# Eleven waits fewer in VectorE's combine loop, and two projection instructions on VectorE instead of GpSimd

## What was changed

In combine, eleven `wait_free` calls of VectorE's body go. Each asked for something that another wait of the same body, directly or through other engines' waits, already ensures. VectorE's computing instructions and their order stay as they are. In project, the addition of EPS to the variances (`pj_ve`) and the copy of the finished statistics into `stat` are now VectorE's; GpSimd keeps the power and the scatters.

```diff
@@ project, VectorE
                             nc.vector.bn_aggr(mv[st.s][:, n, :], bn[st.s][:, n, :]).then_inc(mv_done, 1)
+                        st.wait(dve, mv_done, T)
+                        st.wait_free(dve, pow_done)
+                        nc.vector.tensor_scalar(ve[st.s][:], mv[st.s][:, :, 1], EPS, None, ALU.add).then_inc(ve_done, 1)
                     mid = st.back(3)
...
                                                        in1=mr[st.s][:, :, 0], op0=ALU.mult, op1=ALU.mult
                                                        ).then_inc(mr_done, 1)
+                        st.wait(dve, mr_done)
+                        nc.vector.tensor_copy(K.stat_at(st.j), mr[st.s][:].rearrange("p t a -> p (t a)")
+                                              ).then_inc(stat_done, 1)
@@ project, GpSimd
                     if st.valid():
-                        st.wait(pool, mv_done, T)
-                        nc.gpsimd.tensor_scalar(ve[st.s][:], mv[st.s][:, :, 1], EPS, None, ALU.add).then_inc(ve_done, 1)
                         st.wait_free(pool, mr_done)
...
                                                 ).then_inc(pow_done, 1)
-                    kept = st.back(1)
-                    if kept.valid():
-                        kept.wait(pool, mr_done)
-                        nc.gpsimd.tensor_copy(K.stat_at(kept.j), mr[kept.s][:].rearrange("p t a -> p (t a)")
-                                              ).then_inc(stat_done, 1)
@@ combine, VectorE (one line of context each)
                         st.wait_dma(dve, agg_in, HT)
-                        st.wait_free(dve, S["ge"])
...
                         d.wait(dve, S["F"])
-                        d.wait_free(dve, S["y"], slots=4)
-                        d.wait_free(dve, S["xm"], HT, slots=4)
...
                         st.wait(dve, S["Th"])
-                        st.wait_free(dve, S["q"])
...
                     if d.valid():
-                        d.wait_free(dve, S["ve"])
...
                         d.wait(dve, S["mv"], HT)
-                        d.wait_free(dve, S["rs"])
                         nc.vector.tensor_scalar(ve[d.s][:], mv[d.s][:, :, 1], EPS, None, ALU.add).then_inc(S["ve"], 1)
-                        d.wait_free(dve, S["mb"])
...
                         a.wait(dve, S["gb"])
-                        a.wait_free(dve, S["db"], HT)
...
                         m.wait(dve, S["Mh"])
-                        m.wait_free(dve, S["Y"])
...
                         a.wait(dve, S["rn"])
-                        a.wait_free(dve, S["N"])
...
                         b.wait(dve, S["Oh"])
-                        b.wait_free(dve, S["F"])
```

## The program it belongs to

```python
xn = _layernorm(x)                                   # (x - mean) / sqrt(var + 1e-5)
x = x + _L0_gnn_ref(xn, edge_attr_64, edge_index, ...) + _L0_mix_ref(xn[None], ...)[0]
x = x + _L0_ffn_ref(_layernorm(x)[None], ffn_weight, ffn_bias)[0]
# _L0_mix_ref: q, k = elu(.)+1; out = (q @ sum(k v^T)) / (q . sum(k) + 1e-6); out @ wo + bo
# _L0_gnn_ref: softmax over the edges of a node, then beta * x_r + (1 - beta) * out, beta a sigmoid gate
```

## The kernel as it stood

| what | before |
|---|---|
| median of 3 runs | 3422.37 us (3422.02 to 3422.45) |
| the profiled execution: time, span | 3420.85 us, 3419.1 us |
| busy: PE, DVE, ACT, POOL | 88%, 86%, 58%, 70% of the span |
| project, 60 to 640 us: PE, DVE, ACT, POOL busy | 491, 467, 359, 454 us of 580 |
| combine, 1950 to 3350 us: PE, DVE, ACT, POOL busy | 1306, 1284, 1125, 1053 us of 1400 |
| instruction-fetch queue (q14), 700 to 1500 us (attend) | 2 packets, 0.02 MB |
| instruction-fetch queue (q14), 2000 to 3300 us (combine) | 116 packets, 0.95 MB |

### Its profile

One profiled execution on the slowest core, in us unless ns is written; L12 is line 12 of the kernel. 1 busy time (PEld: TensorE's weight loads), 2 busy tenths in 40 slices (PEclk: granted clock), 3 DMA queues, 4 the chain that ended last, 5 costly groups with the idle time before them and its releaser, 6 DMA issues. The chain is left out here.

```text
span 3419.1 us, 83094 instructions
## 1 busy us (share of the span) xinstructions
PE 2996.6 (88%) x19961; PEld 2717.1 (79%) x19961; DVE 2937.0 (86%) x8489; ACT 1985.3 (58%) x4227; POOL 2405.9 (70%) x2884
## 2 busy tenths in 40 slices
PE   2888888799999999999247689999999999999998
PEld 1666666688888898898235489999999898999998
DVE  4888888788888888888779889999999899999998
ACT  1666666233333333233037677888878787878786
POOL 2888888677777777777124377777777777777775
PEclk8999999999999999999669999999999999999999
DMA  3666666666666666666148733333334343444442
GB/s 119 232 239 242 237 240 232 203 194 193 189 191 193 194 192 193 190 191 177 34 131 272 244 115 106 113 108 111 112 112 113 107 114 105 113 109 112 111 112 77
DMA packets 318197, 544.54 MB, mean 159 GB/s; under 512 B 72786, under 2 KB 141898, under 8 KB 317710
## 3 DMA queue, kind: packets, MB, share of 16 engines
q1 hardware_dynamic: 261442, 435.12, 38.6%
q0 software_dynamic: 56448, 104.73, 13.6%
q10 hardware_dynamic: 144, 3.20, 0.2%
HBM read 329.93 MB, written 214.24 MB: 159 GB/s over the span
## 5 line engine op out<-in xcount | busy, mean ns | idle before, releaser
L1504 POOL DMA_INDIRECT cb_ax<-run_tab,cb_last_edge x392 | 386.7, 987 | 137.8 <-issue 116.6
L849 POOL DMA_INDIRECT at_kv<-kv_tab,at_idx x392 | 397.3, 1014 | 120.2 <-issue 119.2
L855 POOL DMA_INDIRECT at_qd<-q_tab,at_idx x392 | 373.6, 953 | 119.5 <-issue 111.0
L1056 ACT ACTIVATE at_ex<-at_z,minus_one 128x512 f32<-128x512 f32 x196 | 141.8, 724 | 422.6 <-DVE at_z L896 422.6
L1018 PE MATMUL at_acc<-at_xn,at_phi 128*128 128x257 f32 x1568 | 373.5, 381 | 0.0
L226 POOL DMA_INDIRECT pos_tab<-pj_number,pj_pos x294 | 300.0, 1020 | 81.1 <-issue 50.6
L1768 ACT ACTIVATE cb_xm<-cb_x,cb_mb,cb_rs 128x256 f32<-128x256 f32 x392 | 214.5, 594 | 217.2 <-POOL cb_mb L1523 217.2
L180 PE MATMUL at_psK<-mixks_high,at_xnT_low 128*128 128x386 f32 x784 | 299.9, 382 | 33.2 <-DVE at_z L896 33.2
L1018 PEld LDWEIGHTS at_acc<-at_xn,at_phi 128*128 128x128 f32 x1568 | 289.6, 190 | 33.1
L1519 POOL TENSOR_TENSOR cb_rs<-cb_ve,neg_half 128x2 f32<-128x2 f32 x196 | 144.3, 736 | 176.0 <-DVE cb_nm L1604 173.4
L182 PE MATMUL at_psK<-mixks_high,at_xnT_high 128*128 128x386 f32 x784 | 267.7, 341 | 0.0
(11 more groups left out here) (294 smaller groups left out, 11010.0 us busy)
## 6 DMA issues: line engine op xcount, KB each, us to landing
pj_x<-in_x_dram SPq DMA_DIRECT2D x98, 512.0 KB
kv_tab<-pj_pr SPq DMA_DIRECT2D x98, 512.0 KB
at_x<-in_x_dram SPq DMA_DIRECT2D x98, 512.0 KB
cb_x<-in_x_dram SPq DMA_DIRECT2D x196, 256.0 KB, 2.8
out_dram<-cb_y SPq DMA_DIRECT2D x196, 256.0 KB
skip_tab<-at_skip SPq DMA_DIRECT2D x98, 258.0 KB
cb_ax<-skip_tab SPq DMA_DIRECT2D x196, 129.0 KB, 3.1
q_tab<-pj_pr SPq DMA_DIRECT2D x98, 256.0 KB
```

The costliest lines, as they stand in the source:

```text
L849: nc.gpsimd.indirect_dma_start(out=kv[st.slot(6)][:, n, :], out_offset=None, in_=K.kv_tab[:, :], in_offset=bass.IndirectOffsetOnAxis(ap=id ...
L855: nc.gpsimd.indirect_dma_start(out=qd[st.slot(6)][:, n, :], out_offset=None, in_=K.q_tab[:, :], in_offset=bass.IndirectOffsetOnAxis(ap=idx ...
L1504: nc.gpsimd.indirect_dma_start(out=ax[st.slot(8)][:, n, 0:C], out_offset=None, in_=K.run_tab[:, :], in_offset=bass.IndirectOffsetOnAxis(ap ...
```

## On the chip

Faster: a run takes 3.7% less time than it did.

The changed kernel takes 3296.03 us (median of 4 runs, 3295.2 to 3299.34), 0.9631 of the kernel before (95% interval 0.9614 to 0.9647): 126 us less. The time lies 2 us under the predicted range and 22 us under the predicted time.

What follows compares the result with a forecast made beforehand. The prediction took TensorE with VectorE to bound combine at 54.6 us a loop and VectorE to bound project near 5.3 us a unit. 3422 - 80 - 25 = 3317 us; it predicted 3318 us, range 3298 to 3385.

Steps and rivals of the forecast that it cites:

- Inside a loop pass the waits hide behind computing: In combine, VectorE's instructions run without idle time, about 6.78 us a half-unit, so removing waits there gains nothing.
- The loop's code is loaded anew at each branch, and this stops: VectorE's combine loop: code loaded anew every 8 half-units, 22 stops of 4.2 us, 91.9 us, expected to go.
- The stops go because the loop gets shorter, near the size of ScalarE's: VectorE's combine loop falls from some 290 instructions to about 240, near ScalarE's size, which shows no such stop.
- The prediction's rival: Shorter combine loop still straddles what is kept and stops; project's VectorE chain lengthens 0.1 us a unit: 3432 us; slower 0.04.
- TensorE takes over at 54.6 us a loop: In combine, TensorE, busy 54.6 us of 58.5 a loop, shares the pace with VectorE: about 3.7 us a loop, 80 us.
- Project falls from 5.55 to 5.3 us a unit: In project, GpSimd loses 0.62 us of 5.55; VectorE becomes the limit near 5.3 us: 98 times 0.25 is 25 us.
- the 0.45 us that were reckoned: In project, the time a unit that VectorE takes on with the moved work and its own waits: about 0.45 us.
- the 0.7 us taken: In project, the time a unit that VectorE idled for GpSimd before the change: about 0.7 us.
- The sum: Whole kernel: 80 us gained in combine and 25 us in project, 3422 - 80 - 25 = 3317 us.

## Review

### Why the prediction was right in its direction and wrong in its time

The main cause of the measured gain is where VectorE's combine loop lies in its program. In the kernel before, its 292 instructions lie so that code is fetched anew in each loop: the instruction queue moved 102 packets between 2000 and 3150 us, against 5 after the change, and at each of 22 branches VectorE stopped for about 4.2 us, 92 us in all. The second stop of each loop marks a border in the code three instructions behind the loop's first. Four always-satisfied waits put ahead of the otherwise unchanged loop moved it past this border and took the kernel to 3338 us, against 3427 before on the same chip; two such waits, which leave its first instruction ahead of the border, left it at 3425 us (one run). That the loop of before touches three pieces of code, of which two stay loaded, fits the places of all seven kernels that ran, but no trace shows which pieces are held. The other part is project, where 0.32 us a unit were gained, about 33 us up to the start of the next stage.

- *Inside a loop pass the waits hide behind computing.* Right, nearly: with the place of the loop good in both, a loop of 8 half-units takes 54.49 us with the eleven waits and 54.32 without, 0.17 us less, some 4 us of 126.
- *The loop's code is loaded anew at each branch, and this stops.* Right. Over the whole span the instruction queue moved 144 packets before and 33 after, and the 22 stops of 4.2 us are gone.
- *The stops go because the loop gets shorter, near the size of ScalarE's.* Wrong as what decides. The same loop at its full length, moved by four instructions, doesn't stop; with the waits removed but replaced by as many others at the same place it stops again, and the kernel took 3439 us. The change would have won this also without removing a wait: its project part alone took 3301 us, since the instructions that it adds to VectorE's program ahead of combine move the loop past the border. The shorter loop had no stop at either place where it ran: with the combine part of the change alone it begins ahead of the border and crosses it, and the kernel took 3336 us. Whether the long loop would stop at that place, no run shows. The prediction's rival, that the shorter loop still straddles what is kept, named the place as a cause, but only as a reason to go on stopping.
- *TensorE takes over at 54.6 us a loop, so 3.7 of 4.2 us are gained, 80 us.* This is the step that failed most: 4.17 us a loop came, 92 us. The 54.6 us were TensorE's busy time, 1306 of 1400 us, taken as the time that it needs. Between 2000 and 3150 us it was busy 1089.20 us for 8969 matmuls before, 121.4 ns each, and with the change 1148.25 us for 9659, 118.9 ns each, at a loop of 54.32 us and with no VectorE stop. So its busy time for the same work fell by 2%; what the work needs at least, these records do not show. Slower matmuls behind the stops are a part of it. These are the two traces' rows of one matmul form, 2000 to 3150 us, before and then after (least, median and longest in ns):

```profile
L181 PE MATMUL cb_psF<-G_low,cb_qnT_high x631: 276/279/420, 2002.4 to 3149.9; 128*128 128x256 f32 x158
```

```profile
L181 PE MATMUL cb_psF<-G_low,cb_qnT_high x678: 276/279/287, 1999.8 to 3147.3; 128*128 128x256 f32 x170
```

  Before, some took up to 420 ns where the median is 279. Behind the stop that ended at 2305.0 us, in which TensorE stood idle for 2.37 us, its granted clock was 0.50 (1.2 GHz, the lower of its two levels) from 2307.2 to 2310.4 us, and 0.99 over the whole window. After, none took over 287 ns and the granted clock was 1.00 (2.4 GHz).
- *Project falls from 5.55 to 5.3 us a unit, 25 us.* The mechanism was right and the size small: 5.22 us, and the next stage began 33 us earlier. VectorE, which idled 36.4 us in 54 waits for GpSimd's power between 200 and 500 us, idles 0.0 there now and sets the pace. Over 84 units its idle time fell from 0.85 to 0.30 us a unit and its busy time rose from 4.69 to 4.92. So the two instructions cost about 0.23 us of busy time and 0.16 us of idle time ahead of them, 0.39 us against the 0.45 us that were reckoned; 0.71 us of waiting fell away, near the 0.7 us taken.
- *The sum.* 104 us were forecast and 126 measured: 12 us are missing in combine and 8 us in project. Both terms were bounded by the time of an engine that then took less, so the errors add, and the time fell 2 us below the range's low end of 3298 us.

### What to carry to other kernels

Where an engine stops at each branch of a hardware loop, released by nothing but issue, with the instruction queue busy in the same stretch, count the loop's instructions and see where it stands before judging any of them: here a loop of 292 lost 92 us at one place and nothing at another four instructions on. An edit in an earlier stage of the same engine's program moves the loop too, so a gain or loss in a stage that the edit didn't touch may be its place; a few always-satisfied waits ahead of the loop tell the two apart. Do not take the busy share of TensorE in a stage that another engine paces as the time that it needs.

### What the runs showed of the hardware that was not expected

- The fetch of code shows as two separate stops in one loop: 2.8 us from the branch to the loop's first instruction (1.6 us of it with VectorE idle), and 2.31 us at the next border, three instructions on. The Trainium skill (Runtime: NRT & Kernel Launch, Instruction fetch mechanics) calls the crossing of a block's boundary mostly hidden; here the crossing right behind a branch was not, 2.31 us in the kernel before. Of the next border, which by the same page would lie 256 instructions on, VectorE's waits show no stop.
- A shift of a few instructions decides: with the loop moved by two, the second stop came two instructions earlier in it and the time stayed (3425 us, one run); with four, 89 us went.
